# Fills and contexts of an attention layer ordered by pairs of steps

**Trace summary.** The page is one execution under the profiler, slowest core; times in us unless marked ns, Lnnn a source line. Parts: engine busy times, 40 slices in busy tenths (PEclk is TensorE's granted clock), DMA queues, the critical chain, the costliest instruction groups (busy, mean ns, idle before and its releaser), DMA issues. The chain is left out here.

```text
span 276.9 us, 3641 instructions; the slowest of 8 cores (271.0 to 276.9 us)
## 1 busy us (share of the span) xinstructions
PE 257.1 (93%) x1304; PEld 187.2 (68%) x1304; DVE 195.1 (70%) x392; ACT 119.1 (43%) x217; POOL 78.1 (28%) x98
## 2 busy tenths in 40 slices
PE   6869999999999999999989999997899988999990
PEld 5646755555555565565625778897899867899990
DVE  4459777776978678887988399797145679744444
ACT  3352466455454546457587753523011213341111
POOL 3001257010100103520853291076072276100000
PEclk9799999999999999999999999999799997999998
DMA  6799104012113103031224043500500112000010
GB/s 151 192 228 279 54 0 115 2 39 76 40 38 77 38 2 78 8 116 57 57 58 161 11 116 116 142 0 8 165 0 28 57 44 102 0 2 0 32 53 28
DMA packets 13857, 19.17 MB, mean 69 GB/s; under 512 B 1824, under 2 KB 10528, under 8 KB 13840
## 3 DMA queue, kind: packets, MB, share of 16 engines
q1 hardware_dynamic: 13216, 16.78, 21.6%
q0 software_dynamic: 624, 2.17, 2.8%
HBM read 17.38 MB, written 1.57 MB: 68 GB/s over the span
## 5 line engine op out<-in xcount | busy, mean ns | idle before, releaser
L675 DVE CUSTOM_DVE_ANT_0 score_ps<-score_ps,adj_q 128x512 f32<-128x512 f32 x64 | 43.1, 714 | 23.3 <-PE score_ps L861 23.2
L685 DVE TENSOR_TENSOR probs<-score_ps,adj_k 128x512 f32<-128x512 f32 x64 | 41.1, 683 | 1.2 <-PE score_ps L861 1.2
L562 ACT ACTIVATE probs<-probs 128x512 f32<-128x512 f32 x64 | 37.3, 624 | 9.8 <-DVE probs L685 9.7
L875 PE MATMUL ctx_ps<-probs,values 128*64 128x512 f32 x128 | 34.5, 617 | 1.4 <-ACT ctx_raw L567 0.8
L405 POOL TENSOR_TENSOR values<-values,gamma_b 128x384 f32<-128x384 f32 x8 | 8.2, 1022 | 80.1 <-ACT values L536 59.6
L716 DVE TENSOR_TENSOR actl<-act_f,acth 128x512 fp32r<-128x512 f32 x24 | 21.6, 901 | 0.8
L714 DVE CAST acth<-act_f 128x512 fp32r<-128x512 f32 x24 | 16.7, 694 | 7.4 <-ACT act_f L578 7.4
L861 PEld LDWEIGHTS score_ps<-k_hi,q_hi 49*128 49x128 f32 x64 | 6.0, 183 | 22.4 <-DVE probs L685 15.0
L938 PE MATMUL fill_ps<-w2h,acth 128*128 128x384 f32 x60 | 20.8, 347 | 0.0
L938 PE MATMUL fill_ps<-w2h,actl 128*128 128x384 f32 x60 | 20.8, 347 | 0.0
L938 PE MATMUL fill_ps<-w2l,acth 128*128 128x384 f32 x60 | 20.7, 346 | 0.0
(11 more groups left out here) (156 smaller groups left out, 578.0 us busy)
## 6 DMA issues: line engine op xcount, KB each, us to landing
raw_ff<-in_L_gnn_w_dram SPq DMA_DIRECT2D x12, 384.0 KB, 3.5
adj_q<-in_adj_dram SPq DMA_DIRECT2D x8, 256.0 KB, 5.0
adj_k<-in_adjT_dram SPq DMA_DIRECT2D x8, 256.0 KB, 7.9
x_in<-in_xT_dram SPq DMA_DIRECT2D x6, 256.0 KB, 9.5
x_res<-in_x_dram POOLq DMA_DIRECT2D x2, 768.0 KB, 6.1
x_res<-in_x_dram SPq DMA_DIRECT2D x2, 768.0 KB, 5.4
out_dram<-h_rows SPq DMA_DIRECT2D x8, 192.0 KB, 1.9
x_res<-in_L_gnn_wv_dram SPq DMA_DIRECT2D x1, 576.0 KB, 9.2
```

The lines of the kernel that those rows point to most:

```text
L562: act.activation(probs[:, slot, h, :], probs[:, slot, h, :], ACT.Exp).then_inc(exp_done, 1)
L675: dve.tensor_tensor_reduce(out=score_ps[u % 2][h][:], in0=score_ps[u % 2][h][:], in1=adj_q[:, i, :], scale=-1.0, scalar=BIG, op0=ALU.add, ...
L685: dve.tensor_tensor(probs[:, x_no % PROB_SLOTS, h, :], score_ps[u % 2][h][:], adj_k[:, i, :], ALU.add)\
L875: last = pe.matmul(ctx_ps[HALF * h:HALF * (h + 1), :], values[:, b, kc, 2 * pair + h, :], probs[:, x_no % PROB_SLOTS, h, :], start=(kc == ...
```

**Old kernel.**

| what | value |
|---|---|
| time, median of 3 runs (range) | 280.16 us (279.49 to 280.17) |
| the profiled execution's own time | 278.7 us |
| span of its slowest core, of all cores | 276.9 us, 271.0 to 276.9 us |
| TensorE (PE) busy | 257.1 us, 93% |
| VectorE (DVE) busy | 195.1 us, 70% |
| ScalarE (ACT) busy | 119.1 us, 43% |
| GpSimd (POOL) busy | 78.1 us, 28% |
| mean granted clock, slowest core | 0.978 |

**Task.**

```python
q, k, v = heads(x @ wq + bq), heads(x @ wk + bk), heads(x @ wv + bv)    # 8 heads of 48
attn = softmax(q @ k.T * 48 ** -0.5 + adj)                               # 512 x 512 a head
h = rmsnorm(x + (attn @ v) @ wo + bo, alpha1, gamma1)                    # y * rsqrt(mean(y*y) + 1e-6) * alpha + gamma
y = rmsnorm(h + silu(h @ w1 + b1) @ w2 + b2, alpha2, gamma2)             # 384 -> 1536 -> 384
out = layernorm(x + y)
```

**Change tried.**

`SPREAD` is filled anew, so that from step 1 on all fills stand in odd steps, those of two steps in one. The contexts of two steps are done together, in even steps. ScalarE reads C and T first in a step, then takes the exponentials, then reads K, Q and V, then G; it read all of them ahead of the exponentials before. The low parts of G and the reading of W by VectorE move to the step after. A bank freed within a step by C may be used again in that step. The squares of W follow their own table, and the GpSimd addition after them comes one step behind it.

```diff
-          ("K", 2, 0): (0, 0, 0), ("Q", 2, 0): (1, 1, 1), ("V", 3, 0): (2, 2, 2), ("C", 1, 0): (3,), ("K", 3, 0): (3, 3, 4),
-          ("Q", 3, 0): (4, 5, 5), ("N", 0, 0): (6,), ("V", 0, 1): (6, 6, 7), ("C", 2, 0): (7,), ("K", 0, 1): (7, 8, 8),
-          ("Q", 0, 1): (9, 9, 9), ("N", 1, 0): (10,), ("V", 1, 1): (10, 10, 11), ("C", 3, 0): (11,), ("K", 1, 1): (11, 12, 12),
...
-          ("N", 1, 1): (25,), ("W", 3, 0): (26, 26, 26), ("C", 3, 1): (26,), ("G", 0, 1): (28,), ("T", 0, 0): (30,), ("N", 2, 1): (30,),
-          ("T", 1, 0): (31,), ("T", 2, 0): (31,), ("G", 1, 1): (32,), ("N", 3, 1): (33,), ("G", 2, 1): (35,)}
+          ("K", 2, 0): (0, 0, 0), ("V", 3, 0): (1, 1, 1), ("Q", 2, 0): (1, 1, 1), ("C", 1, 0): (3,), ("K", 3, 0): (3, 3, 3),
+          ("Q", 3, 0): (3, 5, 5), ("N", 0, 0): (5,), ("V", 0, 1): (5, 5, 5), ("C", 2, 0): (7,), ("K", 0, 1): (7, 7, 7),
+          ("Q", 0, 1): (7, 9, 9), ("N", 1, 0): (9,), ("V", 1, 1): (9, 9, 9), ("C", 3, 0): (11,), ("K", 1, 1): (11, 11, 11),
...
+          ("N", 1, 1): (25,), ("W", 3, 0): (25, 25, 25), ("C", 3, 1): (27,), ("G", 0, 1): (27,), ("N", 2, 1): (29,),
+          ("T", 0, 0): (29,), ("T", 1, 0): (29,), ("T", 2, 0): (31,), ("G", 1, 1): (31,), ("N", 3, 1): (33,), ("G", 2, 1): (35,)}
...
-LO_AT = {work: s + (work[0] in "KQ") for work, s in STEP.items()}
-FREE_AT = {work: s + (2 if work[0] == "W" else 1) for work, s in LO_AT.items()}
+LO_AT = {work: s + (work[0] in "KQGW") for work, s in STEP.items()}
+FREE_AT = {work: s + (0.5 if work[0] == "C" else 1) for work, s in LO_AT.items()}
+SQUARE_AT = [STEP["W", tt, 0] + (1 if tt < QT - 1 else 2) for tt in range(QT)]
...
-    assert FREE[BANK[work]] <= steps[0], (work, FREE)
+    assert FREE[BANK[work]] < steps[0] + 1, (work, FREE)
...
-GAMMA_LAG = 2
+GAMMA_LAG = 1
...
-            def step(s):
+            def read_banks(s, kinds):
                 for kind, i, b, bank in banks_to_read(s, STEP):
+                    if kind not in kinds:
+                        continue
...
+            def step(s):
+                read_banks(s, "CT" if s >= 0 else "CKQV")
...
                         act.activation(probs[:, slot, h, :], probs[:, slot, h, :], ACT.Exp).then_inc(exp_done, 1)
+                    read_banks(s, "KQV")
+                read_banks(s, "G")
...
-                if s >= 1:
+                if s >= 2 and s % 2 == 0:
+                    context(*X_UNITS[s - 2][1:])
                     context(*X_UNITS[s - 1][1:])
...
                     if (b, f) == (0, 0):
+                        context(*X_UNITS[-2][1:])
                         context(*X_UNITS[-1][1:])
```

More of the change, by code:

```diff
@@ L456, in _ @@
                 for tt in range(QT):
-                    if s == STEP["W", tt, 0] + 1:
+                    if s == SQUARE_AT[tt]:
                         rms(0, tt)
                 for b, tt in GAMMA_BY_POOL:
-                    if s == STEP["W", tt, b] + GAMMA_LAG:
+                    if s == SQUARE_AT[tt] + GAMMA_LAG:
                         add_gamma(pool, b, tt)
@@ L706, in step @@
                 for tt in range(QT):
-                    if s == STEP["W", tt, 0] + 2:
+                    if s == SQUARE_AT[tt] + 1:
                         scale_h(0, tt)
```

**Outcome.** The kernel now needs 1.5% less time.

The changed kernel takes 275.78 us (median of 4 runs, 275.64 to 276.35), the kernel before beside it 280.17 us (279.49 to 280.36). The ratio is 0.9854, with a 95% interval of 0.9818 to 0.9889: 4.4 us less. The profiled execution itself took 275.8 us, with a span of 274.0 us on its slowest core.

A forecast was written before the change was run, and what follows sets the result against it. TensorE was taken to set the pace in attention. From 280.16 us, 6 us saved on changes of kind and 1.9 us given back made 276.0 us, 8 times in 10 between 273.0 and 279.9.

The forecast's parts named there:

- the gain: Attention, TensorE: two fewer changes of kind for each of about 15 pairs, 30 x 0.2 = 6 us.
- the price: Part of the 6 us given back: later maxima, closer up projection, VectorE late, 1.5 to 2 us together, less small waits.
- TensorE sets the pace: Attention: from 75 to 90 us TensorE is busy for all 15 us, VectorE for 11.34 and ScalarE for 7.80.
- The main cause: Attention: each change of kind among scores, fills and contexts costs TensorE about 0.2 us; no matmul is removed.
- the copies of the last maxima: Last pair's maxima, transposed in step 27, one step before use with little other work behind them: about 0.8 us.
- The first up projection: After attention: it follows the last transposed rows more closely, a part of the 1.5 to 2 us given back.
- small waits on exponentials that go: Waits on exponentials that the change removes, taken off the 1.5 to 2 us given back; no size of their own.
- The strongest way to the slower side: VectorE's reads too late in most pairs, 15 x 0.5 = 7.5 us, about 281.7 us; slower by over 0.3%: chance 0.15.
- just fits: Even steps: VectorE has read the scores at 3.2 us; scores needing that bank come 0.3 us after 3.1, unless VectorE is late.

**Why the prediction was right.**

The forecast of 276.0 us stands against 275.78 us measured, 280.17 us before. Its mechanism held. Two of its terms were too large, the gain by 0.9 us and the price by 1.2, and they cancelled; that it came within 0.3 us is luck.

**What bounds the kernel.** The prediction said that TensorE sets the pace in attention. It does, before and after: it is busy for 15.00 of 15 us in a window in the middle of attention in both kernels, and from the first score to the last context it takes 120.2 us where it took 124.1, though the listed waits there are 0.9 us longer.

**The main cause.** The prediction said that each change among scores (49 rows, two heads side by side), fills (the full array) and contexts (64 columns, two heads side by side) costs TensorE time. This is shown by two kernels with the changed order of work that differ only in the place of twelve extra matmuls: behind the fills, where they add no change of kind, the kernel took 277.87 us; between the two groups of scores, where they add 24, it took 282.27 us. That is 4.4 us for 24 changes, 0.18 us each. The change to the kernel takes 30 changes of kind away (95 to 65); they gave back 5.1 us, 0.17 each, and 0.7 us more of waits leave the 4.4 us that were measured (3.1 to 5.1 by the interval). The two kernels price the change between scores and fills; that of contexts is read from the timeline alone. The Trainium skill, "TensorEngine Tiling (Array Packing)", section Key Properties, says that "Changing tiling mode (not just tile) drains the TensorE"; the time lost agrees with it, at 0.39 us for a change to the full array and back. Whether that time is a drain is not shown: at a change the weights' load also starts only with its matmul, where it starts 0.17 us earlier among its like.

**The gross gain was sized at 6 us and was 5.1.** The prediction multiplied 30 changes by 0.2 us, the price that it had read for one kind, from scores to fills. From the first score to the last context the kernel gained 3.9 us, had 0.9 us more of waits, and did four transposes more (0.35 us), so 5.1 us, or 0.17 us a change. The price read was right for its kind: two groups of fills joined save 0.21 us. But about half of the joinings are of contexts, and two contexts in a row save 0.15 (1.87 us for two, 1.01 for one). A price for each kind, read from the same timeline, would have been nearer.

**What is given back was sized at 1.5 to 2 us and was 0.7.** The new waits were sized well. The scores wait 0.99 us for the copies of the last maxima, where 0.8 had been put. One group of scores waits 1.07 us for VectorE, which scales residual rows for 2.30 us ahead of reading them. The first up projection waits for nothing. What failed is the other side, "small waits on exponentials that go": a wait of 0.57 us on exponentials is gone, and one of 0.79 us on the copy of a context, which had no term, so 1.4 us together.

**The order of ScalarE's reads.** The prediction gave it no term, and rightly: with the old order put back alone the kernel took 276.05 us, within the uncertainty of the changed one.

**The strongest way to the slower side.** The prediction put it at 0.5 us a pair of steps, if VectorE reads the scores too late. It took the next scores to want the bank about 3.4 us after the step began and VectorE to be done at 3.2. In the changed kernel these are 3.33 and 3.18 us, so VectorE ends 0.15 us before its bank is wanted. With one context in each step again and the fills left in pairs, the bank is wanted 0.77 us too early in 12 steps, and the kernel took 289.18 us. So "just fits" was right, and the risk larger than the price that it was given. Each half of the change alone is slower than the kernel before: fills in pairs 289.18 us, contexts in pairs 282.17 us (there the scores lose 3.4 us in eight steps, 2.5 of it to the copies of the maxima in four of them). The prediction did not look at this, and what was expected before these two kernels ran, that each half would bring about half of the gain, was wrong.

**What to carry to other kernels.**

Where TensorE is busy all the time, count how often it changes between kinds of tile and read the price of one from the starts in the timeline; batching like with like pays without removing a matmul. Then lay the readers' time against the distance of two writes to the same bank: here two contexts between scores leave 0.15 us, and one is 0.77 us short. Don't judge such a change by its halves, since the half that saves changes of kind may also take away the work that covered a read.

**What the runs showed of the hardware.**

A single full matmul of 0.23 us between two groups of row-tiled ones (49 rows, two side by side) takes 0.62 us; the busy row of TensorE shows none of this as idle. So 100% busy hid about 0.15 to 0.2 us for each of 95 changes.

A stop costs more than its listed wait. Where the scores waited for VectorE in the middle of a step, the profile lists 0.62 us; the pair of score matmuls behind the stop came 0.77 us late, and took 0.1 us longer to the next start, 0.34 for 0.24.

The clock was granted at 1.00 all through attention in the windows read, before and after, 2.4 GHz of its two levels, though in the changed kernel the matmuls stand closer. It fell later, in the feed-forward part: from 185 to 200 us it was 0.89 on core 4 and 0.77 on core 7 after, 1.00 and 0.89 before, on stretches in which TensorE also stood idle for 2.0 to 3.3 us. Whether the closer order has any part in this was not tested; the mean of a kernel's clocks changes by as much from one execution to the next.
